# Small VectorE operands of the router and the layernorms, moved from SBUF into spare PSUM columns

## The diff under test

A bank of PSUM holds 512 f32 columns, and the scan uses 448. `spare(n)` returns the first 64 of the other columns of the bank that TensorE has filled for slot n + 1 and that VectorE scans next. (Its other branch, with the new SBUF tile `small`, is for slots below -1.) Four places use it: the sums in `norm_mean` are written to the spare columns, from where the centring reads them; in `places` the table `first` is copied there, and the comparison reads the copy; the counts are written there, over the copy; and so is the sum ahead of the reciprocal in `share`.

```diff
--- before.py
+++ after.py
@@ -149,6 +149,7 @@
         hc = sb("hc", [128, 8, CH])
         state = sb("state", [128, 2, DS])
         zeros = sb("zeros", [128, 1])
+        small = sb("small", [TT, EX * EX])
 
 
         xa = sb("xa", [TT, 2, KT, C])
@@ -1047,20 +1048,26 @@
                     V.tensor_scalar(x, y, 0.0, None, ALU.max).then_inc(x1_out, 1)
                     dve.wait_ge(x1_out, upto("A", "paths", it))
 
-                def norm_mean(src, st, t, centred):
-                    link(V.reduce_sum(st[:, 0, :], src, axis=AX.X))
-                    V.scalar_tensor_tensor(t[:, 0], bc_last(st[:, 0, :], C), -1.0 / C, src, ALU.mult, ALU.add)\
+                def spare(n):
+                    if n + 1 < 0:
+                        return small[:, :]
+                    return ps[BU[(n + 1) % len(BU)]][0:TT, CH:CH + EX * EX]
+
+                def norm_mean(src, n, t, centred):
+                    sums = spare(n)[:, 0:KT]
+                    link(V.reduce_sum(sums, src, axis=AX.X))
+                    V.scalar_tensor_tensor(t[:, 0], bc_last(sums, C), -1.0 / C, src, ALU.mult, ALU.add)\
                         .then_inc(centred, 1)
 
                 def norm_var(st, t, squared, count, known):
                     dve.wait_ge(squared, count)
                     V.reduce_sum(st[:, 2, :], t[:, 1], axis=AX.X).then_inc(known, 1)
 
-                def tokens_in(it):
+                def tokens_in(it, n):
                     c = e_chunk(it)
                     dve.wait_ge(o_rd, STEPS * it[0] + last_step(c) + 1)
                     after(d_tok, upto("E", "normed", back(it)))
-                    norm_mean(res_of(it, c), statd, tmpd, d_mid)
+                    norm_mean(res_of(it, c), n, tmpd, d_mid)
 
                 def scores(it):
                     dve.wait_ge(m_ps, misc_made("logits", it))
@@ -1068,21 +1075,24 @@
                     V.tensor_tensor(lg[:, 0], ps[MB][0:TT, 0:KT * EX].rearrange("p (k e) -> p k e", e=EX),
                                     bc_last(std[:, side(it), :], EX), ALU.mult).then_inc(m_dve, 1)
 
-                def places(it):
+                def places(it, n):
                     dve.wait_ge(d_ok, upto("E", "compare", it))
-                    link(V.tensor_tensor(ahead, ahead, first[:, :, :].unsqueeze(1).to_broadcast([TT, KT, EX, EX]), ALU.is_gt))
-                    link(V.reduce_sum(lg[:, 1], ahead, axis=AX.X))
-                    V.tensor_scalar(lg[:, 2], lg[:, 1], 0.0, None, ALU.is_equal)
-                    V.tensor_scalar(lg[:, 3], lg[:, 1], 1.0, None, ALU.is_equal).then_inc(s_ok, 1)
+                    least = spare(n).rearrange("p (a b) -> p a b", b=EX)
+                    link(V.tensor_copy(least, first[:, :, :]))
+                    link(V.tensor_tensor(ahead, ahead, least.unsqueeze(1).to_broadcast([TT, KT, EX, EX]), ALU.is_gt))
+                    count = spare(n)[:, 0:KT * EX].rearrange("p (k e) -> p k e", e=EX)
+                    link(V.reduce_sum(count, ahead, axis=AX.X))
+                    V.tensor_scalar(lg[:, 2], count, 0.0, None, ALU.is_equal)
+                    V.tensor_scalar(lg[:, 3], count, 1.0, None, ALU.is_equal).then_inc(s_ok, 1)
 
                 def ask(it):
                     dve.wait_ge(t_ok, upto("E", "lead", it))
                     V.reduce_sum(l1[:, 3, :], lg[:, 5], axis=AX.X).then_inc(e_req, 1)
 
-                def share(it):
+                def share(it, n):
                     dve.wait_ge(e_ok, upto("E", "weigh", it))
-                    link(V.tensor_scalar(l1[:, 5, :], l1[:, 4, :], 1.0, None, ALU.add))
-                    V.reciprocal(l1[:, 5, :], l1[:, 5, :]).then_inc(w_ok, 1)
+                    link(V.tensor_scalar(spare(n)[:, 0:KT], l1[:, 4, :], 1.0, None, ALU.add))
+                    V.reciprocal(l1[:, 5, :], spare(n)[:, 0:KT]).then_inc(w_ok, 1)
 
                 def pair_out(it, i):
                     dve.wait_ge(dn, upto("E", "down", (it, i)))
@@ -1115,23 +1125,23 @@
                     for it in now("A", "paths", n):
                         paths_out(it)
                     for it in now("A", "mean", n):
-                        norm_mean(res_of(it, A_ORD[it[1]]), stat, tmp, x_mid)
+                        norm_mean(res_of(it, A_ORD[it[1]]), n, tmp, x_mid)
                     for it in now("A", "var", n):
                         norm_var(stat, tmp, x_sq, upto("A", "square", it), x_var)
                     for it in now("E", "fold", n - 1):
                         finish(it)
                     for it in now("E", "mean", n):
-                        tokens_in(it)
+                        tokens_in(it, n)
                     for it in now("E", "var", n):
                         norm_var(statd, tmpd, d_sq, upto("E", "square", it), d_var)
                     for it in now("E", "logits", n):
                         scores(it)
                     for it in now("E", "places", n):
-                        places(it)
+                        places(it, n)
                     for it in now("E", "ask", n):
                         ask(it)
                     for it in now("E", "share", n):
-                        share(it)
+                        share(it, n)
                     for it, i in now("E", "down", n - 1):
                         pair_out(it, i)
 
```

## What the kernel has to compute

```
x: (8, 56, 56, 64) f32
# convolutions: 32 parallel bottleneck paths, 64 -> 4 -> (3x3) 4 -> 64, each with batch norm and relu
x = relu(sum over paths of path(x) + x)
t = tokens(x)                        # 8 images x 3136 tokens x 64
# selective scan (Mamba), forward and backward over the tokens of an image
xn = layernorm(layernorm(t)) * gamma + beta
    # per direction: conv over 4 tokens, silu, dt = softplus(...), state of 16 per channel:
    # h = exp(dt * A) * h + dt * B * x ;  y = sum over states of h * C + x * D ;  y * silu(z), projected
t = t + layernorm(t) + mamba_forward(xn) + mamba_backward(xn)
# mixture of experts: 8 experts, the two best of each token
v = layernorm(t)
logits = v @ Wr + br
weights = top 2 of softmax(logits), normed to sum 1
t = t + weighted sum over the two experts of each token (layernorm of v, 64 -> 256, gelu, 256 -> 64)
```

## Baseline

| | |
|---|---|
| median of 3 runs | 4791.32 us |
| the runs | 4791.32, 4798.36, 4772.58 us |
| profiled execution: span | 4797.6 us (the run nearest to it took 4798.36 us) |
| TensorE matmuls busy | 4237.6 us (88%) |
| VectorE busy | 3946.8 us (82%), 5617 instructions |
| GpSimd busy | 3935.2 us (82%) |
| ScalarE busy | 3314.4 us (69%) |
| mean granted TensorE clock | 0.962 of full speed |

### Its profile

How to read it: one execution, slowest core, us unless ns; L and a number is a source line. 1 busy time by engine, 2 the same in 40 slices (tenths; PEclk the granted TensorE clock), 3 DMA queues, 4 the chain that set the end, 5 groups by cost and what they waited for, 6 DMA issues and landing times.

```text
span 4797.6 us, 69755 instructions
## 1 busy us (share of the span) xinstructions
PE 4237.6 (88%) x21206; PEld 1777.2 (37%) x21206; DVE 3946.8 (82%) x5617; ACT 3314.4 (69%) x5382; POOL 3935.2 (82%) x5162
## 2 busy tenths in 40 slices
PE   3677888999999999999989999999999999888887
PEld 1333333333333333333333333333333333333332
DVE  2388888888988888888898989898888888898782
ACT  1455566777777777777767777777777777776675
POOL 1378788889888888898988888889898888898872
PEclk9798999999999999999999999999999999999898
DMA  3457655666656565666666656566656655554430
GB/s 80 107 132 164 150 137 131 141 138 138 143 134 141 138 136 135 140 139 136 141 137 140 146 131 143 132 146 139 141 135 141 140 139 138 134 119 118 98 74 5
DMA packets 255529, 623.06 MB, mean 130 GB/s; under 512 B 105268, under 2 KB 170676, under 8 KB 255028
## 3 DMA queue, kind: packets, MB, share of 16 engines
q1 hardware_dynamic: 255156, 618.60, 56.3%
HBM read 540.85 MB, written 77.65 MB: 129 GB/s over the span
## 4 chain that ended last, share of the span: by engine, by line
PE 37%; POOL 23%; DVE 15%; issue 11%; DMA 8%; ACT 5%; SPq 0%; DVEq 0%; POOLq 0%; ACTq 0%
PE ps L678 9%; POOL hc L1159 8%; PE ps L742 6%; DVE hs L1013 5%; DMA dtb<-dt_scratch 5%; DVE ps L1003 4%; PE ps L691 3%; PE ps L802 3%; PE ps L719 3%; DVE tmpd L1073 2%; ACT hg L892 2%; POOL h L1199 2%; PE ps L813 2%; POOL sp L1172 2%; POOL yw L1259 2%
## 5 line engine op out<-in xcount | busy, mean ns | idle before, releaser
L1159 POOL TENSOR_TENSOR hc<-hs,cb 128x448 f32<-128x448 f32 x1792 | 2026.0, 1137 | 443.9 <-DVE hs L1013 240.7
L1013 DVE TENSOR_TENSOR_SCAN hs<-dtb,state,ps 128x448 f32<-128x448 f32 x1536 | 1754.1, 1142 | 85.6 <-issue 1.1
L1003 DVE TENSOR_TENSOR ps<-ps,bb 128x448 f32<-128x448 f32 x1792 | 1098.4, 613 | 464.3 <-PE ps L678 462.6
L850 ACT ACTIVATE dtb<-dtb,decay 128x448 f32<-128x448 f32 x1792 | 1092.0, 658 | 153.1 <-DMA dtb<-dt_scratch 151.1
L678 PE MATMUL ps<-dux,pick 128*128 128x448 bf16 x3584 | 1036.9, 371 | 114.2 <-DVE hs L1013 102.4
L892 ACT ACTIVATE hg<-ps,be 128x448 f32<-128x448 f32 x896 | 524.1, 631 | 416.5 <-PE ps L742 416.2
L678 PE MATMUL ps<-duz,pick 128*128 128x448 bf16 x1792 | 643.1, 359 | 0.0
L678 PEld LDWEIGHTS ps<-dux,pick 128*128 128x128 bf16 x3584 | 282.7, 100 | 812.9 <-issue 444.1
L742 PE MATMUL ps<-xn,we 64*128 64x448 f32 x1792 | 575.5, 595 | 8.6 <-ACT hg L892 5.4
L881 ACT ACTIVATE rz<-ps,bnb 128x448 f32<-128x448 f32 x448 | 281.4, 628 | 258.5 <-PE ps L726 258.1
L691 PE MATMUL ps<-hc,gather 128*32 128x448 f32 x3584 | 444.7, 565 | 0.0
(11 more groups left out here) (171 smaller groups left out, 6260.3 us busy)
## 6 DMA issues: line engine op xcount, KB each, us to landing
dtb<-dt_scratch SPq DMA_DIRECT2D x448, 896.0 KB, 6.7
slab<-h_scratch SPq DMA_DIRECT2D x168, 290.0 KB, 8.2
dt_scratch<-sp SPq DMA_DIRECT2D x112, 224.0 KB, 1.9
h_scratch<-h2p SPq DMA_DIRECT2D x168, 112.0 KB
h<-h_scratch SPq DMA_DIRECT2D x56, 336.0 KB, 4.3
h_scratch<-h1s SPq DMA_DIRECT2D x56, 232.0 KB, 2.2
xw<-xn_scratch SPq DMA_DIRECT2D x112, 112.8 KB, 2.8
xw<-xn_scratch SPq DMA_DIRECT2D x112, 112.5 KB, 3.9
```

Of the source, the lines that this page charges most:

```text
L850: A.activation(a, a, ACT.Exp, scale=decay[k % 2][:, i:i + 1]).then_inc(a_ok, 1)
L1003: V.tensor_tensor(bank, bank, bb[:, k % 2, :], ALU.mult).then_inc(bu_ok, 1)
L1013: V.tensor_tensor_scan(rev(hs[:, n % RH, :], d), rev(dtb[i // 4][:, i % 4, :], d), rev(bank, d), state[:, d, i:i + 1] if k % STEPS >= 2 el ...
L1159: P_.tensor_tensor(hc[:, n % 8, :], hs[:, n % RH, :], cb[:, k % 2, :], ALU.mult).then_inc(hc_ok, 1)
```

## On the chip

Change in run time: -2.2%.

The changed kernel takes 4681.39 us (median of 4 runs, 4677.42 to 4684.43) against 4790.75 us (the median of the kernel before with a fourth run, of 4790.18 us); the ratio is 0.9776 with a 95% interval of 0.9755 to 0.9796, or 109 us less. The profiled execution took 4684.43 us, its span is 4682.6 us.

What follows compares the result with a forecast made beforehand. The prediction took the comparison as a chain link, with TensorE, the busiest engine, held up by VectorE behind it. Gains of 63 + 12 = 75 us gave 4791 - 75 = 4716, taken as 4720 us, range 4670 to 4775.

Steps and rivals of the forecast that it cites:

- The excess over 425 ns is waiting for GpSimd: Comparison (2134 ns) and two centrings (884, 846 ns): time beyond 425 ns is VectorE waiting for SBUF access shared with GpSimd.
- About 425 ns for all three after the change: Comparison and both centrings on VectorE: about 425 ns each once the second operand lies in PSUM.
- The copy was put at 0.2 us: New 112x64 table copy before the comparison: about 0.2 us, estimated from 425 ns for 112x256, taken off the comparison's 1.7 us.
- the sum in front of the reciprocal, put at 180 ns: VectorE's sum ahead of the reciprocal: falls from 368 ns to an estimated 180, 10 us.
- The danger named: At the ranking: the copy still reads SBUF and waits for GpSimd; with six chained instructions, not five, about 4800 us.
- Three quarters of the comparison's 84 us count, 63 us: Comparison, net of its copy: 1.5 x 56 = 84 us saved on VectorE, three quarters counted as kernel time, 63 us.
- That TensorE could take the time back: Just behind the comparison: TensorE, working 1.98 of 3 us, is held up by VectorE and can recover the time.
- A fifth of the other 59 us counts, 12 us: Centrings (49 us) and sum before the reciprocal (10 us): centrings not among the chain's large lines; a fifth counted, 12 us.

## Review

### Why the time fell, and why by more than forecast

The main cause: the comparison of the scores, which read two SBUF operands, spent 1.7 of its 2.13 us waiting for GpSimd's instructions to end, at a place where TensorE and GpSimd in turn wait for VectorE. With its table in PSUM it takes 420 ns, and the copy of the table 219 ns, 84 us less over 56 times, and the kernel with this part alone was 85 us faster (ratio 0.9820, interval 0.9793 to 0.9847). Three plain reductions put back in front of it, 78 us in all and none with two SBUF operands, lost 82 us of the gain. So VectorE's time at this place counts one for one, and it is VectorE's time, not an access that GpSimd got back.

Point by point:

- **The excess over 425 ns is waiting for GpSimd: right.** Before the change 54 of the 56 comparisons ended 0.28 us after the end of a GpSimd instruction, and the two with none beside them took 0.43 and 0.42 us. All 101 of the 112 centrings that took over 0.5 us ended in the same way. The Trainium skill says the same (SBUF — State Buffer, "Who interferes with whom"): a VectorE instruction with two SBUF inputs contends with a GpSimd instruction that reads SBUF. This trace agrees: 2134 ns with GpSimd busy, 420 with one operand in PSUM.
- **About 425 ns for all three after the change: right** (420, 424, 425). The copy was put at 0.2 us and took 219 ns, and the sum in front of the reciprocal, put at 180 ns, took 154. The danger named, that the copy would itself wait for GpSimd, did not come: its 56 durations lie between 216 and 229 ns.
- **Three quarters of the comparison's 84 us count, 63 us: mis-sized.** It was all of it, 85 us. The share of the chain gave the hint: 2.3% of 4797.6 us is 110 us, of the 119.5 us that the comparisons took. The forecast took a discount for which it named no row. That TensorE could take the time back was right: in the 3 us behind a comparison it worked 1.98 us before and 2.98 after, and the waits of its matmuls for the scan fell from 102.4 to 33.5 us. GpSimd's wait for the ranking's outcome fell as well, from 61.6 to 3.8 us, and came back to 58.7 with the three reductions; the runs do not separate the two.
- **A fifth of the other 59 us counts, 12 us: the size was near, by luck.** With the centrings alone moved the kernel gained 12 us (5 to 18), but not as a fraction of VectorE's 49 us: 51 us of VectorE's time put back at the two centrings cost nothing (4680.01 against 4681.39 us), and 75 us at the experts' centring cost 6 us, within the measurement's doubt. The numbers point to GpSimd instead. The centring with two SBUF operands also held up GpSimd's instruction behind it: the additions of the expert outputs, 168 of them, took 1185 ns on average with the old centring and 1138 with the new, 8 us in all, and GpSimd's part of the chain was 23% before, 25% with the ranking alone moved, and 16% with the centrings alone moved. A delay of 0.51 us put on GpSimd at that place in the changed kernel, 29 us in all, cost 39 us. That the 12 us come from there is argued from these numbers and not shown; no run took away GpSimd's delay alone.
- **What stays open.** 85 and 12 make 97 of the 109 us. The remaining 12 us are the sum in front of the reciprocal (12 us of VectorE's time, 368 to 154 ns, and 17 against the kernel with the ranking alone moved, where it took 459 ns), or come from the parts acting together, or are within the intervals; no run tells these apart.

### What to carry to other kernels

When an instruction of VectorE with two SBUF operands takes several times what the same shape takes with one in PSUM, lay its end beside GpSimd's instructions: if it ends a fixed fraction of a microsecond after one of them each time, the excess is waiting, and moving the smaller operand into columns of a PSUM bank that VectorE already owns can take it away, as it did here. What that is worth is read at the place: the same 75 to 78 us of VectorE's time cost 82 us at the ranking, where TensorE and GpSimd waited for VectorE, and next to nothing at the experts' centring 12 slots earlier, where VectorE had slack. A share of the chain close to the whole time of a group (here 110 of 119.5 us) is a reason to count all of it.

### What the runs showed that was not expected

The comparison did not wait for one GpSimd instruction but for a row of three (1.13, 0.18 and 0.93 us) in 52 of 56 cases, until GpSimd itself had to wait for the comparison's outcome; where it found its turn after the first, it took 1.04 us. What decides between the two is not shown. The Trainium skill calls the shared access an exclusive lock for the whole instruction (SBUF — State Buffer, "SBUF: two separate sides"). The two comparisons that waited for a single instruction agree; in the other 52 two more GpSimd instructions, which started after the comparison had started, went ahead of it as well.

A `tensor_scalar` of only 112x4, from SBUF to SBUF, had the same trouble: before the change it took between 158 and 1128 ns, and 152 to 166 once its output lay in PSUM. The 19 of 56 that took over 250 ns all ended 0.03 us behind the end of a GpSimd instruction.
